# Two transformer blocks on one core: grouping of TensorE's work in a slot of the first block, and the order of GpSimd's work in the second block's first group

### Which function is being tuned?

```python
# block 0, 16 heads of 32
h   = sln(x, cond)                       # layer norm, scaled and shifted by rows made from cond
q, k, v = split(h @ Wqkv.T + bqkv)
att = softmax(q @ k.T) / sqrt(512)
h1  = (att @ v) @ Wp.T + bp + x
x   = sln(h1, cond) + h1
# block 1, one head of 512
h = film(rmsnorm(x, norm1), cond)
Q, K, V = h @ q_w + q_b, h @ k_w + k_b, h @ v_w + v_b
x = x + softmax(Q @ K.T / sqrt(512)) @ V @ proj_w + proj_b
h = film(rmsnorm(x, norm2), cond)
x = x + gelu(h @ w1 + b1) @ w2 + b2
```

### What was edited?

In the first block, keys and queries follow each other directly on TensorE in every slot but the first, and the four calls of transposes come after both. The first slot keeps two calls ahead of the queries. VectorE's copies of the transposes are put together, after the second layer norm's product and ahead of the copy of the queries. In the last four slots the products that make the folded matrices are ordered likewise. In the second block, GpSimd makes the third and fourth norms of the next group ahead of the first two bias sums, in the first group only.

```diff
@@ TensorE, slot t of the first block
-                if t == NB - 1:
-                    pe.wait_ge(g_lo_made, 2)
-                    wq_wk(3, vq_bank)
-                transpose_p(t, 0)
-                transpose_p(t, 1)
+                if t == 0:
+                    transpose_p(t, 0)
+                    transpose_p(t, 1)
                 if ahead:
                     pe.wait_ge(v_copied, t + 2)
                     queries(g + 1, b)
-                elif b < 3:
-                    pe.wait_ge(v_copied, t + 2)
+                else:
+                    pe.wait_ge(v_copied, min(t + 2, NB))
                     if b < 2:
                         wv_wp(2 * b + 1, vq_bank)
                     else:
-                        wq_wk(1, vq_bank)
-                transpose_p(t, 2)
-                transpose_p(t, 3)
+                        if b == 3:
+                            pe.wait_ge(g_lo_made, 2)
+                        wq_wk(2 * b - 3, vq_bank)
+                for j in range(2 if t == 0 else 0, HM):
+                    transpose_p(t, j)
@@ VectorE, slot t
-                copy_pt(t, 0)
-                copy_pt(t, 1)
                 if g + 1 == NG:
                     ...
                 if t > 1:
                     norm2(t - 2)
+                for j in range(HM):
+                    copy_pt(t, j)
                 if g + 1 < NG:
                     copy_q(g + 1, b)
                 elif b < 2:
                     low_wvp(2 * b + 1, vq_bank)
                 else:
                     low_g(2 * b - 3, vq_bank)
-                copy_pt(t, 2)
-                copy_pt(t, 3)
@@ GpSimd, body_b
                 if first:
                     shift(NB - 1)
-                add_bias(GB * g, 0, xrb, cb1, bxr_in[0], loaded(g + 1), bxr)
-                norm_b(g + 1, 2)
-                add_bias(GB * g + 1, 1, xrb, cb1, bxr_in[1], loaded(g + 1), bxr)
-                norm_b(g + 1, 3)
+                    norm_b(g + 1, 2)
+                    norm_b(g + 1, 3)
+                    for b in range(2):
+                        add_bias(GB * g + b, b, xrb, cb1, bxr_in[b], loaded(g + 1), bxr)
+                else:
+                    add_bias(GB * g, 0, xrb, cb1, bxr_in[0], loaded(g + 1), bxr)
+                    norm_b(g + 1, 2)
+                    add_bias(GB * g + 1, 1, xrb, cb1, bxr_in[1], loaded(g + 1), bxr)
+                    norm_b(g + 1, 3)
```

### What does the profiler show before the change?

The page is one execution under the profiler, slowest core; times in us unless marked ns, Lnnn a source line. Parts: engine busy times, 40 slices in busy tenths (PEclk is TensorE's granted clock), DMA queues, the critical chain, the costliest instruction groups (busy, mean ns, idle before and its releaser), DMA issues.

```text
span 1542.2 us, 24532 instructions
## 1 busy us (share of the span) xinstructions
PE 1517.2 (98%) x8992; PEld 1234.6 (80%) x8992; DVE 785.4 (51%) x1616; ACT 593.3 (38%) x1884; POOL 581.1 (38%) x504
## 2 busy tenths in 40 slices
PE   5999999999999999999999999999999999999999
PEld 3888888888887667888878888888888888888887
DVE  5677777777766674555555443242424233252522
ACT  4656565656554455555554322121212121121210
POOL 5657666676654544534453302021211102121100
PEclk9999999999999999999999999999999999999999
DMA  7122222222126234333433210020102002020100
GB/s 258 56 84 82 83 90 78 95 77 90 62 77 232 69 142 146 104 96 104 136 123 126 73 62 22 1 78 3 69 13 68 14 0 82 0 75 7 54 1 28
DMA packets 60237, 117.87 MB, mean 76 GB/s; under 512 B 6352, under 2 KB 10448, under 8 KB 60144
## 3 DMA queue, kind: packets, MB, share of 16 engines
q1 hardware_dynamic: 60144, 116.65, 22.5%
HBM read 91.33 MB, written 25.30 MB: 76 GB/s over the span
## 4 chain that ended last, share of the span: by engine, by line
PE 96%; POOL 2%; DMA 1%; DVE 1%; issue 0%; SPq 0%; POOLq 0%
PE bank L587 27%; PE bank L589 26%; PE bank L588 26%; PE bank L666 4%; PE bank L659 2%; PE bank L677 2%; PE bank L962 2%; PE bank L718 1%; PE bank L883 1%; PE bank L709 1%; PE bank L611 1%; PE bank L986 1%; POOL xa L1747 1%; DMA xa<-xt_in 1%; PE bank L905 0%; PE bank L965 0%
## 5 line engine op out<-in xcount | busy, mean ns | idle before, releaser
L1706 DVE CAST g_hi<-gf 128x512 fp32r<-128x512 f32 x128 | 68.3, 533 | 427.4 <-ACT gf L1270 427.4
L1270 ACT ACTIVATE gf<-bank,cols 128x512 f32<-128x512 f32 x128 | 88.3, 690 | 512.7 <-PE bank L589 512.7
L1105 ACT ACTIVATE pa<-bank,neg_max 128x128 f32<-128x128 f32 x512 | 181.7, 408 | 135.0 <-DVE neg_max L1377 135.0
L587 PE MATMUL bank<-w_hi,g_hi 128*128 128x512 f32 x512 | 200.5, 392 | 0.0
L587 PE MATMUL bank<-hb_hi,w_hi 128*128 128x512 f32 x512 | 199.3, 389 | 0.3 <-DVE vb_lo L1293 0.3
L589 PE MATMUL bank<-w_hi,g_lo 128*128 128x512 f32 x512 | 199.4, 389 | 0.0
L588 PE MATMUL bank<-w_lo,g_hi 128*128 128x512 f32 x512 | 199.2, 389 | 0.0
L589 PE MATMUL bank<-hb_hi,w_lo 128*128 128x512 f32 x512 | 199.2, 389 | 0.0
L588 PE MATMUL bank<-hb_lo,w_hi 128*128 128x512 f32 x512 | 199.2, 389 | 0.0
L1756 POOL TENSOR_TENSOR xrc<-xrc,b 128x512 f32<-128x512 f32 x32 | 48.1, 1532 | 304.7 <-DMA xrc<-x_dram 304.7
L1782 POOL TENSOR_TENSOR pa<-pa,rec 128x512 f32<-128x512 f32 x128 | 132.3, 1042 | 54.4 <-DVE rec L1400 54.3
(11 more groups left out here) (201 smaller groups left out, 3155.8 us busy)
## 6 DMA issues: line engine op xcount, KB each, us to landing
rows<-st_dram SPq DMA_DIRECT2D x32, 512.0 KB, 4.3
xb<-x_dram SPq DMA_DIRECT2D x60, 256.0 KB, 3.0
xa<-xt_in SPq DMA_DIRECT2D x32, 256.0 KB, 4.3
xra<-xt_in SPq DMA_DIRECT2D x32, 256.0 KB, 2.7
x_dram<-h SPq DMA_DIRECT2D x32, 256.0 KB, 2.0
xrb<-x_dram SPq DMA_DIRECT2D x32, 256.0 KB, 3.4
stage_w<-w_in SPq DMA_DIRECT2D x16, 512.0 KB, 3.8
x_dram<-xrb SPq DMA_DIRECT2D x32, 256.0 KB, 2.3
```

The source lines that it names most:

```text
L587: nc.tensor.matmul(dst, w_hi, a_hi, start=start, stop=False)
L1105: last = nc.scalar.activation(pa[:, j, m, :], scores_bank[j][:, m * P:(m + 1) * P], ACT.Exp, bias=neg_max[:, j * C + m:j * C + m + 1], acc ...
L1270: nc.scalar.activation(gf[f % 2][:], bank[f % 2][:], ACT.Gelu, bias=cols[:, B1_COL + f:B1_COL + f + 1])\
L1706: nc.vector.tensor_copy(g_hi[:, r, :], gf[f % 2][:]).then_inc(g_hi_ready, 1)
```

### How fast was the old version?

| | before |
|---|---|
| median of three runs | 1545.44 us |
| profiled execution, its own time | 1544.12 us |
| its span | 1542.2 us |
| mean granted TensorE clock | 0.997 |
| TensorE busy | 1517.2 us (98%) |
| VectorE busy | 785.4 us (51%) |
| ScalarE busy | 593.3 us (38%) |
| GpSimd busy | 581.1 us (38%) |
| TensorE idle between 60 and 640 us | 3.7 us for `xnb` of GpSimd, once; 0.8 us for `pta` of VectorE, once |
| VectorE's mean squares for the third and the fourth norm of group 1 | at 576.91 and 577.99 us |
| VectorE's copies of the transposes in a slot | about 0.6 us each |

### What was predicted before the run?

The prediction took TensorE, busy 98% of the span, as the bound. It summed 3.7 + 1.7 + 0.8 + 0.4 = 6.6 us, taking 1545.4 to 1538.8 us, between 1536.0 and 1542.0.

### What happened to the run time?

About level: a run takes 0.4% less time than it did.

| | before | after |
|---|---|---|
| median, six runs each | 1544.05 us | 1537.80 us (1536.53 to 1539.09) |
| ratio of the two | | 0.996, 95% interval 0.9947 to 0.9973 |
| profiled execution, its own time | 1544.12 us | 1537.32 us |
| its span | 1542.2 us | 1535.4 us |
| mean granted TensorE clock | 0.997 | 0.998 |

The kernel became faster by 6.25 us by the medians (0.4%), 4.2 to 8.2 us by the interval of the ratio. The forecast was 6.6 us less.

A forecast was written before the change was run, and what follows sets the result against it.

The forecast's parts named there:

- The 3.7 us go.: Second block's first group: with norms ahead of bias sums, TensorE's 3.7 us wait for GpSimd's scaled rows disappears.
- Without the idle time no fall of the clock, 1.7 us more.: Behind that wait, TensorE's 3.4 us at a granted clock of 0.51 would not recur, saving 1.7 us.
- 0.03 us in each of 27 slots, 0.8 us.: First block: merged transposes shorten the stretch from keys' end to transposes' end from 4.50 to 4.47 us, 0.8 us over 27 slots.
- The first slot gives back about 0.4 of the 0.8 us.: First slot: the last two copies no longer stand behind the queries' copy, saving about 0.4 of 0.8 us idle.
- The way to slower: First block: queries wait for the values' copy, 0.5 us in 27 slots, losing 13.5 us (1552 us); chance of slower 0.05.

### Why was the prediction right?

The main cause of the 6.25 us less is the new order of GpSimd's work in one place. In the second block's first group TensorE stood still for 3.7 us, waiting for a scaled row of GpSimd, which had its own wait for a transfer queued ahead of that row; behind the wait it ran 3.4 us at a granted clock of 0.51. With the two norms ahead of the bias sums as the only change to the kernel before, that group took 32.59 us in place of 38.07, 5.48 us less, and the kernel 1538.99 us against 1544.75 (ratio 0.9965, 0.9952 to 0.9977).

- **"The 3.7 us go."** Right. The forecast had the third norm done near 579.5 us and the fourth near 581.7; the changed kernel has them at 578.05 and 580.34, with the whole execution 1.4 us earlier at that point, and TensorE asks for the third at 582.19. The bias sums followed as soon as their tiles had landed, and nobody waited for them. Of the 3.7 us about 2.0 were the transfer's and 1.7 the bias sum's and a slower norm's, as the trace shows in which GpSimd was held for the transfer but made the norms ahead of the bias sums.
- **"Without the idle time no fall of the clock, 1.7 us more."** Right in place and size: 5.48 - 3.7 = 1.8 us. The granted clock is 1.00 through the group, which is the 2.4 GHz level, and was 0.51, near 1.2 GHz, behind the old wait. That the wait is the cause, and not the transfers at the same time, is shown by the clock of 1.00 at a DMA share of 0.90 once the wait was gone, and by the return of a low stretch (0.55, behind a wait of 3.79 us) when GpSimd's old order was put into the otherwise changed kernel. The Trainium skill, TensorE: Matmul & The Clock Gate, section "HAM oscillation — how this bites in real kernels", says that a wait for a transfer between bursts of products can drop the engine to its lower clock, so that the next burst starts cold. The trace of the kernel before agrees (0.51 from the first instruction behind the wait); with GpSimd's old order in the changed kernel the first 0.9 us behind the wait still ran at 1.00 and the low stretch came after them. When GpSimd was held back only until the transfer had landed, TensorE waited 1.5 us at the same place and the clock stayed at 1.00 (one trace), so the price of a wait was not in proportion to its length.
- **"0.03 us in each of 27 slots, 0.8 us."** The mechanism was right, the term too small. With TensorE's queries behind its keys and all transposes in one run, a slot is 0.05 us shorter (1.24 us over 26 slots): 0.03 from one change less between transposes and products, 0.01 from the keys' twelve products (2.72 us in place of 2.73), and the rest from the output projection, which takes 2.92 us in place of 2.95 in every other slot. Why it does is not shown.
- **Not foreseen: slot 7.** Slot 7 of the first block is 15.88 and 16.16 us long in the two traces in which transposes stand between keys and queries, and 15.47 or 15.48 in all four in which the queries follow the keys. A transfer that GpSimd needs ahead of its scaling comes late in that slot; in the old order TensorE reached the transposes first and waited 0.3 us, in the new one it has the queries to do meanwhile. That is 0.4 us of the gain, and it was visible before as one slot longer than its neighbours (15.53 us).
- **"The first slot gives back about 0.4 of the 0.8 us."** This term was too large: the wait of the first attention product for the last copies of transposes went from 0.8 to 0.6 us. The forecast gave no working for it. The third copy had started 0.87 us after its transposes (63.89 against 63.02) and now starts 0.63 us after them (64.15 against 63.52), so taking the copy of the queries from ahead of it gave only 0.2 us.
- **The way to slower**, queries that wait for the copy of the values, did not occur: the copy ended 1.0 us ahead of the queries in a middle slot and 0.6 in an early one, the room that had been read from the kernel before.

The sum was 6.6 us forecast, 6.25 by the medians and 6.8 between the two spans. That it came so close is in part luck: slot 7 (0.4 us) was not in the sum, the other slots gave 0.4 us more than it had and the first slot 0.2 less, and the changed kernel's profiled run started 0.3 us later. The absolute forecast of 1538.8 us started from 1545.44, the median of three runs, where six runs gave 1544.05. The regrouping alone measured 1.3 us less (ratio 0.9989, 0.9979 to 0.9999), which by itself is hardly clear of noise; the traces place it.

Two things stay open. In two of the four traces with the new grouping there are slots 0.4 to 0.5 us longer than their neighbours (24 in one, 16 and 24 in the other): TensorE stops 0.2 us ahead of the keys for nothing that the profile shows. The other four traces have no such slot; whether the grouping has a part in it was not tried. And of waits longer than a microsecond past the start, the traces have only those of 1.5, 3.7 and 3.8 us, each in one trace; none between was tried.

### What carries over to other kernels?

When the bound engine has one wait in a kernel that is otherwise full, follow it back through the queue of the engine that releases it: here the needed work was ready 6 us earlier and stood behind another item's transfer. Count the stretch behind the wait as well, by its granted clock; here it added half of the wait again. Merging equal kinds of work on a full engine pays hundredths of a microsecond for each boundary, here 0.03 us. In a single slot it can do more, as work that is consumed later tolerates a late supplier (0.4 us here), so look for single slots that are longer than their neighbours.

### What did the runs show of the hardware?

- TensorE's granted clock fell to 0.51 at once after a wait of 3.72 us in one trace, and in another 0.9 us after work had resumed behind a wait of 3.79 us; in both it stayed low for some 3.4 us. After 1.46 us of waiting it did not fall.
- Going from transposes to fp32r products and back cost 0.03 us: with one such change less the stretch took 4.47 us in place of 4.50. The second product of a run starts 0.31 or 0.32 us behind the first instead of 0.23, but the eight transposes ahead take 0.79 us from start to start, against 0.87 when more transposes follow.
